# Routed feed-forward of a decoder: the inner layer made transposed, its first weights loaded for each tile, its biases added by ScalarE and VectorE

### Which function is being tuned?

```python
logits = x @ router_W + router_b
w, idx = jax.lax.top_k(logits, K)                       # K = 2
w = jax.nn.softmax(w, axis=-1)
gates = jnp.einsum('bske,bsk->bse', jax.nn.one_hot(idx, E, dtype=x.dtype), w)
xhat = (x - mu) * jax.lax.rsqrt(var + EPS)
h = xhat[:, :, None, :] * ln_g + ln_b
a = jax.nn.gelu(jnp.einsum('bseh,ehf->bsef', h, W1) + b1, approximate=False)
y = jnp.einsum('bsef,efh->bseh', a, W2) + b2            # H = 256, FF = 1024, E = 8
y = y + x[:, :, None, :]
out = jnp.einsum('bseh,bse->bsh', y, gates)
```

### Which lines change?

The first product is made transposed: a 128 x 128 block of W1 is the stationary operand and rowsT (128 columns) moves, 16 matmuls for a tile, so the result is hiddenT itself; the eight transposes and VectorE's copies go. ScalarE applies Gelu in eight pieces, each with its b1 as bias of one value for each partition. b2 is added by VectorE as it takes the answer out of PSUM, from a copy broadcast to all partitions. W1 is no longer kept in SBUF: SyncE loads the 1 MB of the tile's expert for each tile, into two buffers by turns. In SyncE's step k the load of W1 for k+2 stands ahead of that of the rows for k+2. TensorE's order in step k becomes: first product of k+1, turn the rows of k+2, second product of k. The splitting of the biases into bf16 parts by GpSimd and their DRAM tensor go.

```diff
@@ route_ahead
-    W1 = keep.enter_context(nc.sbuf_tensor("route_W1", [P, E * DB, FF], F32))
...
-             (W1[:].rearrange("p (e b) f -> p e b f", e=E), w["W1"], W1_loaded),
@@ route_to_two, before the loop
...
-                    sp.wait_ge(parts_ready, 5)
-                    sp.wait_ge(small_loaded, 64)
-                    sp.dma_start(bias_dram, parts[:]).then_inc(parts_stored, 16)
                     sp.dma_start(W2[:].rearrange("p (e b) f -> p e b f", e=E), w["W2"]).then_inc(W2_loaded, 16)
-                    sp.wait_ge(parts_stored, 16)
+                    sp.wait_ge(small_loaded, 48)
...
@@ the loop: SyncE
-                    def load_b1(k, h):
+                    def load_W1(k, h):
                         e = expert_of(sp, k)
-                        sp.dma_start(b1[h][:], bias_dram[bass.ds(e, 1), :, 0:FF].rearrange("a b c -> (a b) c")).then_inc(b1_loaded[h], 16)
+                        sp.dma_start(W1[h][:], w["W1"][:, bass.ds(e, 1), :, :].rearrange("p a b f -> p (a b) f")).then_inc(W1_loaded[h], 16)
...
-                        sp.dma_start(b2[h][:], bias_dram[bass.ds(e, 1), :, FF:FF + D].rearrange("a b c -> (a b) c")).then_inc(b2_loaded[h], 16)
+                        sp.dma_start(b2[h][:], w["b2"][bass.ds(e, 1), :].broadcast_to([P, D])).then_inc(b2_loaded[h], 16)
...
                         if follow >= 2:
+                            sp.wait_ge(product_ready, k * 2 + 2)
+                            load_W1(k + 2, h)
                             sp.wait_ge(turned_ready, k + 1)
                             load_rows(k + 2, h)
-                            sp.wait_ge(product_ready, k + 1)
-                            load_b1(k + 2, h)
                         sp.wait_ge(answer_kept, k + 2)
                         sp.dma_start(answers[bass.ds(k * P, P), :], answer[h][:]).then_inc(stored[h], 16)
                         if follow >= 2:
                             load_b2(k + 2, h)
...
@@ the loop: TensorE
-                    def first_product(k, j, h, half):
...
+                    def first_product(k, j, h):
+                        pe.wait_ge(W1_loaded[h], j * 16 + 16)
+                        pe.wait_ge(rowsT_ready, k * DB + DB)
+                        for f in range(FB):
+                            for b in range(DB):
+                                last = nc.tensor.matmul(hiddenT_ps[h][:, f, :], W1[h][:, b, f * P:(f + 1) * P], rowsT[h][:, b, :],
+                                                        start=(b == 0), stop=(b == DB - 1))
+                            if f % (FB // 2) == FB // 2 - 1:
+                                last.then_inc(product_ready, 1)
...
                         if follow >= 1:
-                            first_product(k + 1, j + h, 1 - h, 0)
-                        pe.wait_ge(hidden_ready, k * 1 + 1)
-                        for f in range(FB):
-                            last = nc.tensor.transpose(hiddenT_ps[:, f, :], hidden[h][:, f * P:(f + 1) * P], ident[:])
...
-                            first_product(k + 1, j + h, 1 - h, 1)
+                            first_product(k + 1, j + h, 1 - h)
                         if follow >= 2:
                             turn(j + 1, h)
                         second_product(k, j, h)
@@ the loop: ScalarE
                     def gelu(k, h):
-                        act.wait_ge(product_ready, k + 1)
-                        nc.scalar.activation(hidden[h][:], hidden_ps[h][:], ACT.Gelu).then_inc(hidden_ready, 1)
+                        e = expert_of(act, k)
+                        for f in range(FB):
+                            if f % (FB // 2) == 0:
+                                act.wait_ge(product_ready, k * 2 + (2 * f // FB + 1))
+                            nc.scalar.activation(hiddenT[h][:, f, :], hiddenT_ps[h][:, f, :], ACT.Gelu,
+                                                 bias=b1[:, bass.ds(e, 1), f]).then_inc(hidden_ready, 1)
 
                     def step(k, j, h, follow):
+                        if follow >= 2:
+                            scale_rows(k + 2, h)
                         if follow >= 1:
                             gelu(k + 1, 1 - h)
...
@@ the loop: VectorE
                     def step(k, j, h, follow):
...
+                        dve.wait_ge(stored[h], j * 16 + 16)
+                        dve.wait_ge(answer_ready, k + 1)
+                        dve.wait_ge(b2_loaded[h], j * 16 + 16)
+                        nc.vector.tensor_tensor(answer[h][:], answer_ps[:, 0:D], b2[h][:], ALU.add).then_inc(answer_kept, 1)
```

More of the change, by code:

```diff
@@ L832, in route_ahead @@
     rb = keep.enter_context(nc.sbuf_tensor("route_rb", [E, 1], F32))
-    W1_loaded = keep.enter_context(nc.semaphore("route_W1_loaded"))
     router_loaded = keep.enter_context(nc.semaphore("route_router_loaded"))
@@ L842, in route_ahead @@
     ahead = [(rw[:], w["router_W"], router_loaded), (rb[:], w["router_b"], router_loaded),
-             (W1[:].rearrange("p (e b) f -> p e b f", e=E), w["W1"], W1_loaded),
              (slots.rearrange("(p j) d -> p j d", p=P), zero[:].unsqueeze(1).broadcast_to([P, NT, D]), slots_zeroed)]
-    return (W1, rw, rb, slots, W1_loaded, router_loaded, slots_zeroed), ahead
+    return (rw, rb, slots, router_loaded, slots_zeroed), ahead
 HEADS = 16
@@ L890, in route_to_two @@
     NT = route_tiles(w)
-    W1, rw, rb, slots, W1_loaded, router_loaded, slots_zeroed = kept
+    rw, rb, slots, router_loaded, slots_zeroed = kept
     BIG = 3.0e38
@@ L894, in route_to_two @@
     answers = nc.dram_tensor("route_answers", [NT * P, D], F32).ap()
-    bias_dram = nc.dram_tensor("route_bias", [E, 3, FF + D], BF16).ap()
     with ExitStack() as outer:
@@ L906, in route_to_two @@
         ln_b = keep("ln_b", [P, E, DB])
+        b1 = keep("b1", [P, E, FB])
         W2_loaded = outer.enter_context(nc.semaphore("route_W2_loaded"))
@@ L932, in route_to_two @@
             nth = sb("nth", [P, NT])
-            b12 = sb("b12", [E, FF + D])
-            left = sb("left", [E, FF + D])
-            parts = sb("parts", [E, 3, FF + D], BF16)
             logit_ps = ctx.enter_context(nc.psum_tensor("route_logit_ps", [E, 4, 512], F32))
@@ L943, in route_to_two @@
             mean2, var, root, rstd, shift = (sb(n, [P, TILES]) for n in ("mean2", "var", "root", "rstd", "shift"))
-            gap_ready, egap_ready, chained, parts_ready, parts_stored = sem("gap_ready"), sem("egap_ready"), sem("chained"), sem("parts_ready"), sem("parts_stored")
+            gap_ready, egap_ready, chained = sem("gap_ready"), sem("egap_ready"), sem("chained")
             with nc.Block() as block:
@@ L948, in _ @@
                 def _(sp):
-                    for to, what in ((b12[:, 0:FF], w["b1"]), (b12[:, FF:FF + D], w["b2"]),
-                                     (ln_g[:], w["ln_g"]), (ln_b[:], w["ln_b"])):
+                    for to, what in ((b1[:], w["b1"]), (ln_g[:], w["ln_g"]), (ln_b[:], w["ln_b"])):
                         sp.dma_start(to, what).then_inc(small_loaded, 16)
-                    sp.wait_ge(parts_ready, 5)
-                    sp.wait_ge(small_loaded, 64)
-                    sp.dma_start(bias_dram, parts[:]).then_inc(parts_stored, 16)
                     sp.dma_start(W2[:].rearrange("p (e b) f -> p e b f", e=E), w["W2"]).then_inc(W2_loaded, 16)
-                    sp.wait_ge(parts_stored, 16)
+                    sp.wait_ge(small_loaded, 48)
                 @block.tensor
@@ L994, in _ @@
                     G = nc.gpsimd
[L995 to L1004, removed]
                 @block.scalar
@@ L1104, in route_to_two @@
             rowsT = [sb(f"rowsT{h}", [P, DB, P]) for h in range(2)]
[L1105 to L1109, removed]
+            W1 = [sb(f"W1_{h}", [P, DB, FF]) for h in range(2)]
+            b2 = [sb(f"b2_{h}", [P, D]) for h in range(2)]
+            hiddenT = [sb(f"hiddenT{h}", [P, FB, P]) for h in range(2)]
             answer = [sb(f"answer{h}", [P, D]) for h in range(2)]
             turned_ps = ps("turned_ps", [P, 512])
-            hidden_ps = [ps(f"hidden_ps{h}", [P, FF]) for h in range(2)]
-            hiddenT_ps = ps("hiddenT_ps", [P, FB, P])
+            hiddenT_ps = [ps(f"hiddenT_ps{h}", [P, FB, P]) for h in range(2)]
             answer_ps = ps("answer_ps", [P, 512])
@@ L1116, in route_to_two @@
             rows_loaded = [sem(f"rows_loaded{h}") for h in range(2)]
-            b1_loaded = [sem(f"b1_loaded{h}") for h in range(2)]
+            W1_loaded = [sem(f"W1_loaded{h}") for h in range(2)]
             b2_loaded = [sem(f"b2_loaded{h}") for h in range(2)]
-            product_ready, hidden_ready, hiddenT_ready, hiddenT_kept = sem("product_ready"), sem("hidden_ready"), sem("hiddenT_ready"), sem("hiddenT_kept")
-            answer_ready, answer_kept, ones_ready = sem("answer_ready"), sem("answer_kept"), sem("ones_ready")
+            product_ready, hidden_ready = sem("product_ready"), sem("hidden_ready")
+            answer_ready, answer_kept = sem("answer_ready"), sem("answer_kept")
```

(43 more changed lines are left out.)

### What did one profiled run look like?

The page is one execution under the profiler, slowest core; times in us unless marked ns, Lnnn a source line. Parts: engine busy times, 40 slices in busy tenths (PEclk is TensorE's granted clock), DMA queues, the critical chain, the costliest instruction groups (busy, mean ns, idle before and its releaser), DMA issues. The chain is left out here.

```text
span 2267.2 us, 30773 instructions
## 1 busy us (share of the span) xinstructions
PE 1897.1 (84%) x10000; PEld 1180.1 (52%) x10001; DVE 1199.1 (53%) x2166; ACT 858.2 (38%) x1406; POOL 462.0 (20%) x325
## 2 busy tenths in 40 slices
PE   6989999999978997099999975669999899960794
PEld 3357676776667995055655543413333333340583
DVE  5466576666653445111111116478888788859512
ACT  2476566656412333122222212215665565530011
POOL 0026565666601111500000014210000000000141
PEclk9799999999989999599999997869999899975697
DMA  2001111111115001400000026151020102020164
GB/s 68 2 19 39 35 40 33 38 36 35 29 71 202 0 0 39 186 27 28 26 29 26 29 74 185 29 184 38 2 51 8 46 2 51 3 75 0 71 181 120
DMA packets 68674, 122.42 MB, mean 54 GB/s; under 512 B 11348, under 2 KB 47915, under 8 KB 67776
## 3 DMA queue, kind: packets, MB, share of 16 engines
q1 hardware_dynamic: 62416, 108.36, 15.0%
q0 software_dynamic: 6144, 12.59, 2.1%
HBM read 84.85 MB, written 36.07 MB: 53 GB/s over the span
## 5 line engine op out<-in xcount | busy, mean ns | idle before, releaser
L1892 DVE TENSOR_REDUCE heads_partial<-heads_round 128x1 f32<-128x401 f32 (+11 forms) x715 | 370.1, 577 | 84.8 <-PE heads_round L1794 47.0
L567 POOL TENSOR_TENSOR mamba_read<-mamba_state,mamba_c_all 128x1024 f32<-128x1024 f32 x128 | 301.0, 2352 | 315.0 <-DVE mamba_state L555 163.4
L1876 ACT ACTIVATE heads_probs<-heads_scores 128x1024 f32<-128x1024 f32 (+4 forms) x296 | 260.3, 918 | 211.8 <-PE heads_scores L1823 106.4
L555 DVE TENSOR_TENSOR_SCAN mamba_state<-mamba_decay,mamba_a_log,mamba_ring 128x512 f32<-128x512 f32 x192 | 236.1, 1268 | 119.9 <-ACT mamba_decay L523 93.3
L1794 PE MATMUL heads_round<-heads_k,heads_q 96*128 96x401 bf16 (+11 forms) x715 | 227.9, 360 | 24.7 <-DVEq L1907 15.7
L1270 DVE COPY route_hiddenT<-route_hiddenT_ps 128x512 f32<-128x512 f32 x78 | 50.3, 686 | 374.6 <-PE route_hiddenT_ps L1216 374.6
L478 PE MATMUL mamba_y_ps<-mamba_read,ident 128*128 128x512 f32 x512 | 240.4, 593 | 0.0
L523 ACT ACTIVATE mamba_decay<-mamba_dt,mamba_rate 128x512 f32<-128x512 f32 x256 | 184.5, 721 | 95.8 <-DVE mamba_state L555 92.5
L463 PEld LDWEIGHTS mamba_ring<-mamba_diag_b,mamba_x 128*128 128x128 f32 x1536 | 185.9, 192 | 44.4 <-issue 43.5
L463 PE MATMUL mamba_ring<-mamba_diag_b,mamba_x 128*128 128x128 f32 x1536 | 187.2, 275 | 2.2 <-issue 2.2
L1823 PE MATMUL heads_scores<-heads_q,heads_k 99*128 99x512 bf16 (+4 forms) x592 | 170.9, 359 | 5.0 <-issue 5.0
(11 more groups left out here) (430 smaller groups left out, 2771.4 us busy)
## 6 DMA issues: line engine op xcount, KB each, us to landing
mamba_c_all<-mamba_spread SPq DMA_DIRECT2D x64, 256.0 KB, 3.1
heads_q<-heads_q SPq DMA_DIRECT2D x20, 384.0 KB, 5.6
heads_k<-heads_k SPq DMA_DIRECT2D x20, 300.2 KB, 8.9
route_slots<-route_zero SPq DMA_DIRECT2D x1, 4992.0 KB, 38.1
route_rows<-route_slots SPq DMA_DIRECT2D x39, 128.0 KB, 2.0
route_answers<-route_answer SPq DMA_DIRECT2D x39, 128.0 KB
choice_W<-in_L_ffn_W1T_dram SPq DMA_DIRECT2D x8, 512.0 KB, 3.8
choice_W<-in_L_ffn_W3T_dram SPq DMA_DIRECT2D x8, 512.0 KB, 4.7
```

Of the source, the lines that this page charges most:

```text
L555: nc.vector.tensor_tensor_scan(state[p % STATES][:, u % PAIR, :], decay[u % DECAYS][:], ring[:, slot_of_unit[u] % RING, :], carry[:, n, m: ...
L567: nc.gpsimd.tensor_tensor(read[p % READS][:], state[p % STATES][:], c_all[k % 2][:].unsqueeze(1).broadcast_to([P, PAIR, C]), ALU.mult).the ...
L1876: nc.scalar.activation(probs[u % 2][0:m, 2 * p:2 * p + 2, c:512], scores[p][0:m, :, c:512], ACT.Exp, scale=SCALE).then_inc(probs_ready, 1)
L1892: V.reduce_max(partial[:, j * GT + t, c:c + 1], source[:, 0:size], AX_X).then_inc(piece_done, 1)
```

### What were the times without the change?

| | |
|---|---|
| time, median of 3 runs | 2270.65 us (2269.73 to 2271.49) |
| profiled execution, its own time | 2268.89 us |
| span in its profile | 2267.2 us |
| busy: TensorE matmul / weight load | 1897.1 us (84%) / 1180.1 us (52%) |
| busy: VectorE / ScalarE / GpSimd | 1199.1 / 858.2 / 462.0 us |
| mean granted TensorE clock | 0.908 of full |
| DMA over the span | 122.42 MB, mean 54 GB/s |
| the routed loop | about 965 to 1348 us of the span |

### Faster or slower?

Run time went up by 8.6%.

The changed kernel takes 2466.26 us (median of 4 runs, 2461.87 to 2467.01) where the kernel before takes 2270.19 us beside it: a ratio of 1.0863 with a 95% interval of 1.0844 to 1.0883. It is slower by 196 us. The span of its profile is 2465.2 us, 198.0 more than before, and the mean granted clock 0.869 in place of 0.908.

What follows compares the result with a forecast made beforehand. The prediction took SyncE's chain of store and loads to bound the routed loop: 2270 us before, plus 137 for the chain over 37 steps, plus 37 for the clock, near 2440 us, range 2340 to 2510.

Steps and rivals of the forecast that it cites:

- The term for the clock: Routed loop: TensorE pauses about 5 us a round, the lowered granted clock then costs 1.0 us more a step, 37 us.
- the chain's term: Routed loop: SyncE's store, b2, W1 and rows, then TensorE's second product, make a 13.3 us round, 3.7 more, 137 us.
- TensorE's own work: Routed loop: falls to about 7.8 us a step with the new first product; alone it would save some 70 us.
- queue up behind W1: SyncE's loads: the rows land in order behind W1's 1 MB, both needing about 5.4 us from W1's issue.
- Rows before the turn, 2200 us: Routed loop: issues run ahead of TensorE, whose 7.8 us then hold, 2200 us; faster was given 0.04.
- Rows not held up by W1, a step of 10 us, 2290 us: Routed loop: rows land 2 us after their issue, step 10 us, about 2290 us; no chance of its own.
- Traffic and form as rivals: Routed loop, from the experiments: 1 MB a tile, or the new form, costs by itself; no size or chance in the prediction.

### Why was the prediction right, and where it was off?

The prediction was 2440 us, 2340 to 2510, slower with 0.94; 2466.26 us were measured. The direction, the mechanism and the range held. The term for the clock was about half of what it measured, and the chain's term was 13 us too large, which hid part of that.

**The main cause.** The changed kernel is slower by 196 us because SyncE asks for a tile's rows only after a chain that begins with the answer of the step before (store, b2, then the 1 MB of W1), and TensorE turns those rows in the very step in which they are asked for, ahead of its second product. The rows landed 4.7 us after their issue in place of 2.0, and TensorE stood about 5 us a step waiting for them. Less what the new form saves of TensorE's work, that wait cost 124 us, and the lower clock of the work right behind it another 72 us. Asking for the rows ahead of W1, with nothing else changed, gave 2284.4 us in place of 2466.3; asking for them one step earlier, with W1 left in front, gave 2201.0 us, less than the 2270.2 us of the kernel before.

**TensorE's own work was said to fall to about 7.8 us a step, worth some 70 us.** It falls further. With the rows asked for a step earlier TensorE was busy 7.4 us a step; the step is 7.93 us, as TensorE then waits some 0.6 us a step for W1, and the kernel is 65 us faster than before (ratio 0.9704, 0.9681 to 0.9728). The 32 instructions of the first product take 3.73 us against the 3.7 estimated. In the changed kernel this gain is present and covered by the wait for the rows.

**The chain of issues was said to bound the loop, a round being 13.3 us without the clock.** Its terms can be laid beside those of one step: end of the second product to the store 0.6 us (measured 0.63), store to b2 1.35 (1.13), b2 to W1 1.35 (1.26), W1's issue to the rows' landing 5.4 (5.42), turn to the end of the second product at full clock 4.56 (4.7, in the kernel with the rows ahead of W1). With TensorE kept busy in the pause by matmuls whose results nobody reads, so that its clock stayed at 1.00, a step was 13.2 us between the turns and 12.84 us as a mean over the whole loop, and the kernel took 2394.0 us: 124 us over the kernel before, where the sum had 137. The single terms vary: the read of an expert number and the load behind it took 1.26 us in one step and 1.67 in the next.

**The rows were said to queue up behind W1.** They did: they landed 4.7 us after their issue where they had taken 2.0 in the kernel before; with W1 issued behind them, 3.0. The Trainium skill, "DMA: Bandwidth & Descriptors", section "Queues, rings and completion order", states that each DMA engine consumes the descriptors of one issuing engine's queue in the order of the ring. By that rule a small load issued behind a large one is begun behind it. The landing times of 4.7, 3.0 and 2.0 us agree, and so does the prediction's reading that three loads issued 0.4 us apart land some 1.3 us after one another.

**The clock was taken as 1.0 us a step, 37 us.** This is the term that was mis-sized: it measured 2.0 us a step, 72 us. From the turn to the end of the second product the changed kernel took 6.2 and 7.2 us in two steps that follow each other, at granted clocks of 0.67 and 0.58, where the same work took 4.7 us at 1.00: 1.5 and 2.5 us more. Filling the pause with matmuls made the kernel 72 us faster. The 1.0 us came from a stretch of 8 us of the kernel before, said to follow a pause of 4 us, with a mean clock of 0.79. The stretch does not follow the pause but contains it, at a clock of 1.00, and all of the loss lies behind it (stretch, length, busy times, then the clock as the third number from the end):

```profile
700.00:702.00 2.00, 0.00 (x0) 0.00 (x0) 1.85 (x2) 0.08 (x1) 1.46 (x3) 1.00 1.08 386
702.00:704.00 2.00, 0.34 (x3) 0.34 (x4) 0.00 (x0) 1.61 (x2) 0.00 (x0) 1.00 1.09 388
704.00:705.00 1.00, 1.00 (x8) 0.91 (x7) 0.02 (x1) 0.65 (x2) 0.00 (x0) 0.80 1.08 386
705.00:706.00 1.00, 1.00 (x4) 0.80 (x3) 1.00 (x2) 0.44 (x1) 0.00 (x0) 0.50 1.10 390
706.00:707.00 1.00, 1.00 (x4) 0.81 (x3) 0.27 (x1) 0.00 (x0) 0.00 (x0) 0.50 1.08 383
707.00:708.00 1.00, 1.00 (x4) 0.72 (x4) 0.00 (x0) 0.00 (x0) 0.00 (x0) 0.50 1.09 389
```

Read either way the loss is 1.7 us (0.21 of 8 us, or 0.2 and three times 0.5 of one us), and nothing in the row speaks for 1.0. With 1.7 us the term would have been 62 us and the sum 2469 us. With the measured 72 us the sum would have been 2270 + 137 + 72 = 2479 us, 13 over the measured time; that is the 13 us by which the chain's term was too large. What counts is the clock over the work that follows the pause. The Trainium skill, "TensorE: Matmul & The Clock Gate", section "HAM oscillation — how this bites in real kernels", describes a loop whose every pass waits for a DMA and starts its matmuls at the lower clock each time. That is what the trace of the changed kernel shows: 0.67 and 0.58 after pauses of 4.9 and 5.3 us, 1.00 in the first product that follows.

**The two other outcomes that were named.** "Rows before the turn, 2200 us" was given as the way to the other side: it did not come about here, because the chain does not run ahead of TensorE, but it is what asking a step earlier makes of the kernel, 2201 us. That the two times agree so closely is in part luck: TensorE's work is 7.4 us and not 7.8, and waits for W1 make up the difference. "Rows not held up by W1, a step of 10 us, 2290 us" is what exchanging the two loads gives: 10.02 us and 2284 us. Here too two differences cancel. The prediction kept the issue of W1 (1.35 us) in front of the rows and let them land in 2.0 us, 3.35 us in all; with the loads exchanged the rows were issued 0.55 us behind b2 and took 3.03 us, 3.58 us in all.

**Traffic and form as rivals.** Leaving out the W1 loads gave 2291.8 us, no better than having them behind the rows at 2284.4 us; and the kernel that asks for the rows a step earlier moved 179 GB/s in its loop at 7.93 us a step. The old form with W1 loaded ahead of the rows took 2494.8 us. So asking for the rows behind W1, in the step in which they are turned, makes the loss, and neither the traffic nor the new form does; with that loss gone the new form is the faster one by 65 us.

**What stays open.** The parts of a step add up. TensorE's work from the turn to the end of the next first product takes 8.3 us at full clock (in the kernel with the filled pause), the pause is 5.0 us on average (180.7 us of waits in 36 steps after the first), and the clock costs 2.1 us (15.3 us between turns against 13.2): 15.4 us, where 15.3 were measured. Not shown is why the rows take 3.0 us without W1 in front of them where they took 2.0 before. The load of b2, grown from 1.5 to 128 KB, is the likely reason; in the old form with W1 loaded ahead of the rows, whose b2 load is still small, they landed after 4.4 us and not 4.7. Why the clock fell after some pauses of 1.6 to 2.2 us and not after most is open too. The kernels without W1 loads, with the old form and with the filled pause were run once each; their differences of 174 us from the changed kernel, 226 us from the kernel before and 72 us from the changed kernel are far outside the 0.4% by which runs of one kernel differ here. Turning the rows behind the second product, which might also have hidden the wait, was not tried.

### What carries over to other kernels?

When a large load is added to a loop, look at which small load now stands behind it in the same queue, and how many steps ahead of its use that one is asked for: the order of two loads in SyncE's step was worth 182 us here, and asking for the rows one step earlier, with the order left as it was, 265 us. A load issued by an engine that has just waited for the end of the previous step is late by the whole chain in front of it, and since each load with an expert number was issued 1.1 to 1.7 us after the issue ahead of it in the changed kernel, that chain is long before a byte moves. Price a pause of TensorE as the pause plus the slowed work behind it, and take the second from a stretch that begins where the work resumes: its length times the share of the clock that is missing.

### What did the runs show of the hardware that was not expected?

- A pause of 3.46 us in the old form with W1 loaded ahead of the rows was followed by a second product of 6.68 us at a clock of 0.55. Pauses of 4.9 and 5.3 us in the changed kernel were followed by second products of 5.23 and 6.22 us in place of 3.72. Pauses of 1.4 to 2.3 us mostly left the clock at 1.00, but not always: with the rows ahead of W1 four of the 36 second products behind such a pause took 5.0 to 5.2 us, after pauses of 1.9 us, and in the kernel without W1 loads seven took 4.9 to 6.8 us, after pauses of 1.6 to 2.2 us.
- Matmuls whose results nobody reads made the kernel faster by 72 us (2394.0 against 2466.3 us), with the clock at 1.00 where it had been 0.58 to 0.67 behind the pause.
- A load of 128 KB that copies one row of 1 KB to all 128 partitions took 2.9 to 3.2 us to land, against 1.7 us for a store of 128 KB and 2.0 us for the load of 128 KB of rows in the kernel before.
